# A transformer layer in split float32: one stationary operand for both parts of v, and one copy of x^T

**Profiler page.** How to read it: one execution, slowest core, us unless ns; L and a number is a source line. 1 busy time by engine, 2 the same in 40 slices (tenths; PEclk the granted TensorE clock), 3 DMA queues, 4 the chain that set the end, 5 groups by cost and what they waited for, 6 DMA issues and landing times.

```text
span 1931.5 us, 34773 instructions
## 1 busy us (share of the span) xinstructions
PE 1892.1 (98%) x10816; PEld 1643.1 (85%) x10816; DVE 1113.6 (58%) x2758; ACT 1110.5 (57%) x2623; POOL 773.8 (40%) x1286
## 2 busy tenths in 40 slices
PE   8999999999999999999999999999999999999997
PEld 6788988889888898888989888898898988889876
DVE  5737557374663746647475473755737456374653
ACT  5647556474664746546565565755647456474654
POOL 4716335063450625416254251533506335062341
PEclk9999999999999999999999999999999999999999
DMA  5401102020010200102001020010201002010010
GB/s 142 126 1 38 40 9 69 2 64 14 13 65 2 77 1 17 61 2 77 1 17 61 10 69 1 26 52 10 69 1 49 29 10 69 1 61 1 17 42 17
DMA packets 51409, 69.41 MB, mean 36 GB/s; under 512 B 7696, under 2 KB 44304, under 8 KB 51216
## 3 DMA queue, kind: packets, MB, share of 16 engines
q1 hardware_dynamic: 51216, 67.01, 10.8%
HBM read 54.41 MB, written 12.58 MB: 35 GB/s over the span
## 4 chain that ended last, share of the span: by engine, by line
PE 92%; ACT 3%; issue 2%; DVE 2%; POOL 1%; DMA 1%; SPq 0%; ACTq 0%; POOLq 0%; DVEq 0%
PE psum L932 30%; PE psum L934 27%; PE psum L933 27%; PE psum L993 6%; ACT prob L614 1%; PE psum L1040 1%; DVE ctx_l L742 1%; ACT kh L596 1%; DVE pt_l L740 1%; DMA xt_raw<-in_x_t_dram 0%; DVE prob L776 0%; ACT w_h L586 0%; ACT pt_h L621 0%; DMA stage_x<-in_L_gnn_w_dram 0%; ACT ctx_h L629 0%
## 5 line engine op out<-in xcount | busy, mean ns | idle before, releaser
L476 POOL TENSOR_SCALAR prob<-prob,rrec 128x256 f32<-128x256 f32 x512 | 278.8, 556 | 276.7 <-DVE rrec L783 276.7
L491 POOL TENSOR_SCALAR ms<-ss 128x1 f32<-128x1 f32 x128 | 31.6, 247 | 792.0 <-ACT psum L661 706.5
L813 DVE SCALAR_TENSOR_TENSOR sil<-tnh,sil 128x512 f32<-128x512 f32 x192 | 137.9, 718 | 316.7 <-ACT sil L650 316.7
L614 ACT ACTIVATE prob<-prob,nmax 128x256 f32<-128x256 f32 x512 | 255.0, 501 | 67.6 <-DVE nmax L776 66.8
L776 DVE CUSTOM_DVE_ANT_0 prob<-psum,nadj 128x256 f32<-128x256 f32 x512 | 196.4, 421 | 151.3 <-PE psum L934 147.8
L934 PE MATMUL psum<-w_h,g_l 128*128 128x384 f32 x768 | 258.5, 337 | 0.0
L933 PE MATMUL psum<-w_l,g_h 128*128 128x384 f32 x768 | 257.6, 335 | 0.0
L932 PE MATMUL psum<-w_h,g_h 128*128 128x384 f32 x768 | 257.5, 335 | 0.0
L649 ACT ACTIVATE tnh<-psum,hb 128x512 f32<-128x512 f32 x192 | 131.9, 687 | 217.1 <-PE psum L934 217.1
L932 PE MATMUL psum<-x1t_h,w_h 128*128 128x512 f32 x576 | 228.7, 397 | 1.2 <-issue 1.2
L933 PE MATMUL psum<-x1t_l,w_h 128*128 128x512 f32 x576 | 229.0, 398 | 0.0
(11 more groups left out here) (118 smaller groups left out, 4641.7 us busy)
## 6 DMA issues: line engine op xcount, KB each, us to landing
xt_raw<-in_x_t_dram SPq DMA_DIRECT2D x48, 256.0 KB, 4.1
x<-in_x_dram SPq DMA_DIRECT2D x64, 192.0 KB, 2.6
out_dram<-x SPq DMA_DIRECT2D x64, 192.0 KB, 1.9
xg<-in_x_dram SPq DMA_DIRECT2D x62, 192.0 KB, 3.4
nadj<-in_adj_dram SPq DMA_DIRECT2D x16, 512.0 KB, 3.9
stage_x<-in_L_gnn_w_dram SPq DMA_DIRECT2D x12, 384.0 KB, 3.3
stage<-in_L_gnn_wq_dram SPq DMA_DIRECT2D x1, 576.0 KB, 4.0
stage<-in_L_gnn_wk_dram SPq DMA_DIRECT2D x1, 576.0 KB, 6.4
```

What stands on the lines that cost most here:

```text
L476: last = pool.tensor_scalar(prob[:, s % SLOTS, q * N:(q + 1) * N], prob[:, s % SLOTS, q * N:(q + 1) * N], rrec[:, c:c + 1], 0.0, ALU.mult, ...
L614: act.activation(part, part, ACT.Exp, bias=nmax[:, c:c + 1], scale=-1.0, accum_out=rsum[:, c:c + 1]).then_inc(exp_done, 1)
L813: dve.scalar_tensor_tensor(out=sil[:, f % 2, :], in0=tnh[:, f % 2, :], scalar=1.0, in1=sil[:, f % 2, :], op0=ALU.add, op1=ALU.mult).then_i ...
```

**Timings so far.**

| | before |
|---|---|
| median of 3 runs | 1943.31 us (1943.23 to 1946.19) |
| profiled execution: span | 1931.5 us |
| TensorE (PE) busy | 1892.1 us, 98%, 10816 matmuls |
| VectorE (DVE) busy | 1113.6 us, 58% |
| ScalarE (ACT) busy | 1110.5 us, 57% |
| GpSimd (POOL) busy | 773.8 us, 40% |
| mean granted TensorE clock | 0.996 |

**Task.**

```python
q = split_heads(x @ wq + bq); k = split_heads(x @ wk + bk); v = split_heads(x @ wv + bv)
scores = einsum('bhqd,bhkd->bhqk', q, k) * scaling + attn_bias[:, None]
attn = softmax(scores)
ctx = einsum('bhij,bhjd->bhid', attn, v)          # 8 heads of 48
x = rmsnorm(x + ctx @ wo + bo, alpha1, gamma1)
x = rmsnorm(x + silu(x @ w1 + b1) @ w2 + b2, alpha2, gamma2)
return layernorm(x_in + x)                        # x: 32 x 256 x 384, F = 1536
```

**Modification.** v_h and v_l become one tile of 128 columns for each head: 48 high, 16 zeros, 48 low, 16 zeros. One matmul with it multiplies both parts; it runs on the high and on the low part of the probabilities, and the product of the two low parts is thus included. The context comes out as two halves of partitions. ScalarE copies the lower one with the bias, VectorE adds the upper, and the sum is split anew: by GpSimd for the first three pairs of heads, by ScalarE and VectorE for the last. x^T has one set of buffers; its next load waits for all projections of the block, its splits move to later steps, and so do the thirds of PARTS.

```diff
-    XT_AT = (1, 3, 7)
+    XT_AT = (10, 11, 12)
-    PARTS = (3, 3, 0, 3, 1, 2, 1, 2, 1, 2, 1, 1, 1, 1, 1, 1)
+    PARTS = (3, 3, 0, 3, 1, 2, 2, 2, 2, 0, 0, 0, 0, 2, 2, 2)
...
-        v_h, v_l = put("v_h", [P, NT, D], F32R), put("v_l", [P, NT, D], F32R)
+        v_hl = put("v_hl", [P, NT, H, P], F32R)
...
+        ctx_b = put("ctx_b", [P, NPAIR, TB], at=cursor[0])
+        ctx_h = put("ctx_h", [P, NPAIR, TB], F32R)
+        ctx_s = put("ctx_s", [P, NPAIR, TB], at=cursor[0])
+        ctx_l = put("ctx_l", [P, NPAIR, TB], F32R)
...
+            def next_xt(i):
+                sp.wait_ge(proj_done, i * PROJ + PROJ)
+                for k in range(KT):
+                    load_xt(i + 1, k)
...
                     for t in range(NT):
+                        if t == 2 and more:
+                            next_xt(i)
                         sp.wait_ge(out_done, j * NT + t + 1)
...
+            def ctx_split(i, p):                      # GpSimd
+                pool.wait_ge(ctx_sum, i * H + 2 * p + 2)
+                pool.sem_inc(pool_past, 1)
+                pool.tensor_scalar(ctx_h[0:PW, p, :], ctx_s[0:PW, p, :], 1.0, 0.0, ALU.mult, ALU.add)\
+                    .then_inc(ctx_pool_hi, 1)
+                pool.wait_ge(ctx_pool_hi, i * (NPAIR - 1) + p + 1)
+                pool.tensor_tensor(ctx_l[0:PW, p, :], ctx_s[0:PW, p, :], ctx_h[0:PW, p, :].bitcast(F32), ALU.subtract)\
+                    .then_inc(ctx_pool_lo, 1)
...
                         if more and s == XT_AT[k]:
-                            split_xt(i + 1, 1 - odd, k)
+                            split_xt(i + 1, k)
+                    if s >= 9 and (s - 9) % 4 == 0:
+                        ctx_split(i, (s - 9) // 4)
+                ctx_split(i, NPAIR - 2)
...
-            def ctx_high(i, hd):
+            def ctx_second(i, hd):                    # ScalarE
-                act.activation(ctx_h[64 * a:64 * a + m, p, :], psum[0:m, CTX_BANK[hd % 2], :], ACT.Identity,
-                               bias=bvc[64 * a:64 * a + m, p:p + 1]).then_inc(ctx_hi, 1)
+                act.activation(ctx_b[64 * a:64 * a + m, p, :], psum[64:64 + m, CTX_BANK[hd % 2], :], ACT.Identity,
+                               bias=bvc[64 * a:64 * a + m, p:p + 1]).then_inc(ctx_part, 1)
+            def ctx_last_high(i):
+                act.wait_ge(ctx_sum, i * H + H)
+                act.activation(ctx_h[0:PW, NPAIR - 1, :], ctx_s[0:PW, NPAIR - 1, :], ACT.Copy).then_inc(ctx_hi, 1)
...
-            def ctx_low(i, hd):
+            def ctx_total(i, hd):                     # VectorE
+                dve.wait_ge(ctx_part, i * H + hd + 1)
+                dve.tensor_tensor(ctx_s[64 * a:64 * a + m, p, :], psum[0:m, CTX_BANK[hd % 2], :],
+                                  ctx_b[64 * a:64 * a + m, p, :], ALU.add).then_inc(ctx_sum, 1)
+            def ctx_last_low(i):
+                dve.wait_ge(ctx_hi, i + 1)
+                low(ctx_l[0:PW, NPAIR - 1, :], ctx_s[0:PW, NPAIR - 1, :], None, ctx_h[0:PW, NPAIR - 1, :], ctx_lo)
...
             def context(i, s):                        # TensorE
-                    last = three(psum[0:m, CTX_BANK[hd % 2], b * N:(b + 1) * N],
-                                 v_h[:, b * QT + kt, cols], v_l[:, b * QT + kt, cols],
-                                 pt_h[:, s % 2, ps], pt_l[:, s % 2, ps], start=(kt == 0), stop=(kt == QT - 1))
+                    both = v_hl[:, b * QT + kt, hd, :]
+                    pe.matmul(o, both, pt_h[:, s % 2, ps], start=(kt == 0), stop=False)
+                    last = pe.matmul(o, both, pt_l[:, s % 2, ps], start=False, stop=(kt == QT - 1))
...
             def out_proj(i, t, pairs):
-                        pe.wait_ge(ctx_lo, i * H + 2 * (p + 1))
+                        if p < NPAIR - 1:
+                            pe.wait_ge(ctx_pool_lo, i * (NPAIR - 1) + p + 1)
+                        else:
+                            pe.wait_ge(ctx_lo, i + 1)
```

More of the change, by code:

```diff
@@ L108, in resnorm_kernel @@
         sw, nmean, sv, msv, rstd = [put(n, [P, NT]) for n in ("sw", "nmean", "sv", "msv", "rstd")]
-        v_h, v_l = put("v_h", [P, NT, D], F32R), put("v_l", [P, NT, D], F32R)
+        v_hl = put("v_hl", [P, NT, H, P], F32R)
         nadj = put("nadj", [P, NT, N])
[L113 to L120, removed]
+        over_xt = cursor[0]
+        xt_h = put("xt_h", [P, KT, TB], F32R)
+        xt_raw = put("xt_raw", [P, KT, TB], at=cursor[0])
+        xt_l = put("xt_l", [P, KT, TB], F32R)
+        xg_last = put("xg_last", [P, 2, D], at=over_xt)
         over_x1 = cursor[0]
@@ L127, in resnorm_kernel @@
         over_ctx = cursor[0]
-        ctx_h, ctx_l = put("ctx_h", [P, NPAIR, TB], F32R), put("ctx_l", [P, NPAIR, TB], F32R)
+        ctx_b = put("ctx_b", [P, NPAIR, TB], at=cursor[0])
+        ctx_h = put("ctx_h", [P, NPAIR, TB], F32R)
+        ctx_s = put("ctx_s", [P, NPAIR, TB], at=cursor[0])
+        ctx_l = put("ctx_l", [P, NPAIR, TB], F32R)
         g_h = put("g_h", [P, 4, TB], F32R, at=over_ctx)
@@ L196, in resnorm_kernel @@
         exp_done = sem("exp_done")
+        ctx_part = sem("ctx_part")
         ctx_hi = sem("ctx_hi")
+        ctx_pool_hi = sem("ctx_pool_hi")
+        ctx_pool_lo = sem("ctx_pool_lo")
+        ctx_sum = sem("ctx_sum")
         sq1_done = sem("sq1_done")
@@ L348, in load_chunk, with load_xt @@
                                  ).then_inc(w_in[c], 16)
-            def load_xt(i, odd, k):
-                sp.dma_start(xt_raw[odd][:, k, :], x_t[k * P:(k + 1) * P, bass.ds(i * TB, TB)])\
+            def load_xt(i, k):
+                sp.dma_start(xt_raw[:, k, :], x_t[k * P:(k + 1) * P, bass.ds(i * TB, TB)])\
                     .then_inc(xt_in[k], 16)
@@ L358, in load_x, with loads_and_stores @@
                 sp.dma_start(dst, xf[bass.ds(i * TB + t * P, P), :]).then_inc(arrived, 16)
[L360 to L368, removed]
+            def next_xt(i):
+                sp.wait_ge(proj_done, i * PROJ + PROJ)
+                for k in range(KT):
+                    load_xt(i + 1, k)
+            def loads_and_stores(i, tail=True, more=True):
                 if tail:
@@ L379, in loads_and_stores @@
                     for c in range(EARLY, NCHUNK):
+                        if c == NCHUNK - 4:
+                            next_xt(i)
                         load_chunk(c)
@@ L395, in loads_and_stores @@
                 if not more:
-                    sp.wait_ge(proj_done, i * PROJ)
+                    sp.wait_ge(proj_done, i * PROJ + PROJ)
                     for t in range(2):
@@ L405, in load_pair_bias @@
                     sp.dma_start(tile[64 * a:64 * a + DH, :], src[a], allow_slow_non_contiguous=True).then_inc(arrived, 16)
-            load_xt(0, 0, 0)
+            load_xt(0, 0)
             load_chunk(0)
-            load_xt(0, 0, 1)
+            load_xt(0, 1)
             load_chunk(1)
-            load_xt(0, 0, 2)
+            load_xt(0, 2)
             sp.wait_ge(zero_done, 1)
@@ L423, in _ @@
             load_adj(0)
-            loads_and_stores(0, 0, tail=False)
+            loads_and_stores(0, tail=False)
             with sp.Fori(1, NBLK - 2, 2) as i:
-                loads_and_stores(i, 1)
-                loads_and_stores(i + 1, 0)
-            loads_and_stores(NBLK - 1, 1, more=False)
+                loads_and_stores(i)
+                loads_and_stores(i + 1)
+            loads_and_stores(NBLK - 1, more=False)
             j = NBLK - 1
@@ L439, in _, with split_xt @@
         def _(pool):
-            def split_xt(i, odd, k):
+            def split_xt(i, k):
                 pool.wait_ge(xt_in[k], i * 16 + 16)
                 pool.sem_inc(pool_past, 1)
-                raw, high, low = xt_raw[odd][:, k, :], xt_h[odd][:, k, :], xt_l[odd][:, k, :]
+                raw, high, low = xt_raw[:, k, :], xt_h[:, k, :], xt_l[:, k, :]
                 pool.tensor_scalar(high, raw, 1.0, 0.0, ALU.mult, ALU.add).then_inc(xt_hi, 1)
@@ L451, in first_split @@
                 pool.wait_ge(xt_in[k], 16)
-                pool.tensor_scalar(xt_h[0][:, k, :], xt_raw[0][:, k, :], 1.0, 0.0, ALU.mult, ALU.add)\
+                pool.tensor_scalar(xt_h[:, k, :], xt_raw[:, k, :], 1.0, 0.0, ALU.mult, ALU.add)\
                     .then_inc(first_hi[k], 1)
                 pool.wait_ge(first_hi[k], 1)
-                pool.tensor_tensor(xt_l[0][:, k, :], xt_raw[0][:, k, :], xt_h[0][:, k, :].bitcast(F32), ALU.subtract)\
+                pool.tensor_tensor(xt_l[:, k, :], xt_raw[:, k, :], xt_h[:, k, :].bitcast(F32), ALU.subtract)\
                     .then_inc(first_lo[k], 1)
@@ L530, in tail_step, with work @@
                     add_xg(j, s - 2)
-            def work(i, odd, tail=True, more=True):
+            def work(i, tail=True, more=True):
                 for s in range(STEPS):
@@ L570, in _ @@
             negate_adj(0)
-            work(0, 0, tail=False)
+            work(0, tail=False)
             with pool.Fori(1, NBLK - 2, 2) as i:
-                work(i, 1)
-                work(i + 1, 0)
```

(76 more changed lines are left out.)

**Predicted.** It took TensorE, busy 98% at full clock, to bound the kernel: 3.8 us saved, 4.2 to 4.5 given back, about +0.6 us in each of 16 blocks, and a little more, gave 1955 us, range 1905 to 1985.

**Outcome.** The edit cost 5.7% of the run time.

The changed kernel takes 2053.12 us (median of 4, 2047.64 to 2058.5), the kernel before 1943.67 us on the same chip: ratio 1.0573, 95% interval 1.0541 to 1.0605. It does 512 matmuls fewer and is 109 us slower. The two profiled executions lie 125 us apart in span, more than the medians: the span of the kernel before is 11.7 us under its shortest timed run, that of the changed kernel 1.8 us under its longest.

What follows compares the result with a forecast made beforehand.

Steps and rivals of the forecast that it cites:

- 0.6 us a block: Whole block, 16 blocks: the forecast net loss after savings and costs, about +0.6 us a block; chance of slower 0.54.
- Two passes instead of three save 61 us, and a stationary operand of 128 columns costs nothing.: TensorE's context matmuls: 512 passes fewer at 0.12 us save 61 us, 3.8 us a block, with no charge for the wider operand.
- GpSimd's line makes TensorE wait 3 to 3.5 us a block at step 13.: Steps 9 to 13: GpSimd's three normalisations and three splits take 8.5 us; TensorE waits 3 to 3.5 us a block.
- The chain of the last pair costs about 1 us a block.: Block's end: one more copy and subtraction for the last context head, partly covered by output projection, about 1 us more.
- a little for steps that VectorE and ScalarE then set: Steps whose pace VectorE and ScalarE then set: a small extra loss beyond +0.6 us a block, given no figure.
- 3.8 saved, 4.2 to 4.5 given back: Sum per block: 3.8 us saved by fewer context passes, 4.2 to 4.5 us given back, about +0.6 us.
- The way to the other side, that the slack of three steps absorbs the splits.: Slack between softmax and transposes absorbs the splits: under 1 us lost per block, about 1905 us; chance of faster 0.38.

**Why the prediction was wrong.**

The forecast was slower, 1955 us; the kernel took 2053 us. The side was right, the size wrong by a factor of nine: 12 us forecast, 109 us measured. The side hung on 0.6 us a block between two sums of some 4 us, so that it came out is in part luck.

The main cause: x^T kept once makes TensorE wait for GpSimd's late splits, and TensorE then works at the lower clock level, which cost more than those waits. The new context alone made the kernel 22 us faster (ratio 0.989); x^T kept once alone, with its later splits and thirds of projections, made it 70 us slower (1.0356). The new context with the new order of projections, but with x^T in two sets, took 1952.9 us; the whole change, which differs from it in the loop by x^T alone, took 2053.1 us. The difference is about 95 us, when each is taken against its own runs of the kernel before.

Point by point:

- *Two passes instead of three save 61 us, and a stationary operand of 128 columns costs nothing.* Right as a price: the matmuls with the wide operand start 0.12 us apart. But even by itself the new context kept only 22 us of it; 18 us went into the split of the last pair, about 8 into waits for the normalised and split probabilities, and 13 us were not traced.
- *GpSimd's line makes TensorE wait 3 to 3.5 us a block at step 13.* Right. Waits for the low part of x^T are 50.7 us, 3.4 us in each of the 15 blocks that have a next one. GpSimd works without a real gap through three normalisations, the split of the context and two splits of x^T. In one block that took 10.0 us and not the 8.5 forecast, for two small instructions of another normalisation (0.55 us the longer) stand in the line too. Moving the context's splits behind those of x^T gave back some 30 us.
- *The chain of the last pair costs about 1 us a block.* Right: 17.2 us in 16 blocks.
- *"a little for steps that VectorE and ScalarE then set".* Too little: the order of projections without x^T kept once, on top of the new context, cost 37 us.
- The step that failed is the sum, "3.8 saved, 4.2 to 4.5 given back". (Its own terms, 3 to 3.5 and 1, make 4 to 4.5.) It took a wait to cost its own length and put nothing down for the clock, which it took to stay full. Around these waits the granted clock fell to half in each of the 15 blocks that have a next one: mean 0.946 where it was 0.996. In the two profiled executions, 125 us apart, TensorE stood idle 87 us longer (125.9 and 39.4 us), and it was busy 38.7 us longer (1930.8 and 1892.1 us) although 61 us of passes were gone; with the new context alone its busy time fell by 44.5 us. So some 80 to 100 us went into matmuls at the lower clock, an estimate from these rows. In one block the two steps 13 and 14 took 15.42 us at a clock of 0.59. Their work at the full clock is about 6.7 us: the 5.76 us of before, two thirds more of projections (six matmuls of 512 columns, 0.23 us apart) and four context matmuls less (0.12 us each). The waits in them are 3.7 us. The remaining 5.0 us are what the clock took, an estimate too. The sum then is, for this block: 3.2 ahead (2.1 of it projections put off to later steps), 9.7 lost in steps 13 and 14 (1.4 of it those projections), 1.3 lost after them, 7.75 us slower.
- *The way to the other side, that the slack of three steps absorbs the splits.* It did not come. GpSimd needs 3 us for a normalisation and a split of x^T, while TensorE passed the four steps that the new order leaves without projections (9 to 12, the thin steps) in 8.7 us, 2.2 us each. With GpSimd's context splits out of the way and the next block's projections put one step later, the wait for x^T was still 38.0 us and moved to the later splits.

That a fall of the clock costs more than its wait is shown where x^T is kept once alone. TensorE waits 2.1 to 2.2 us there in nearly every block, and after two of these waits the clock stayed up. From the end of one wait to the end of the next the same 677 matmuls then took 120.42 us; where the clock fell, they took 124.57 us, with the same idle time. For the changed kernel no run kept the wait and held the clock, so its 5 us a block and 80 to 100 us in all are worked out from rows. Adding 42 us of matmuls to the thin steps was meant to hold the clock; the kernel took 2066 us and the clock still fell after a wait of 2.1 us, but 16 us of pauses that no other run has spoil that test.

The Trainium skill bears on this in "TensorE: Matmul & The Clock Gate", section "A second HAM failure mode: psum-queue depth-cycling": it tells of a kernel in which TensorE idles briefly between groups of matmuls, often enough that its clock swings between the two levels, and in which the throughput suffers from the changes. The trace here is alike: no single wait of the block told above is over 1.5 us, and the clock was down for 12.5 us.

**What to carry to other kernels.**

Where TensorE sets the pace at the full clock, price a new wait by what it does to the clock too: look whether the stretch around it is being thinned by the same change, and count the stretch after it at half speed as the bad case. A buffer given up for room (here for the wider v) turns an early, slack piece of work into a late one; ask which in-order engine does that work and what stands ahead of it. Here the half of the change that saved work was worth 1.1%, and the half that paid for its room cost 3.6% alone.

**What the runs showed of the hardware that was not expected.**

- The granted clock fell after waits of 0.88 and 1.40 us with one group of four transposes (0.66 us) between them, in steps that held fewer matmuls than before, and stayed at the lower level for 12.5 us, of which only 1.44 us was a further wait.
- The same wait did not always bring the fall. With x^T kept once alone the clock fell after a wait of 2.16 us (0.96 over the 124.57 us that followed) and stayed up after one of 2.15 us (1.00 over 120.42 us).
- Adding matmuls to the thin steps did not keep the clock up: with 0.7 us more in each of four steps the mean clock rose only from 0.946 to 0.956. Six pauses of 2.3 to 2.9 us, which that run alone has, take part of the gain: after one of them the clock was 0.56 for 7.1 us.
- A saving and a cost did not add: 22 us gained by the context alone and 70 us lost by x^T alone would make 48 us, the two together lost 109. Part of the difference is shown, about 30 us that came back when the context's splits no longer stood ahead of those of x^T; the rest was not taken apart.
